# A transformer layer on eight cores: the down projection by seven Strassen products instead of eight block products

## What was changed

The down projection is cut in pairs of 128 output rows, pairs of token blocks of 512 and pairs of blocks of h rows. One step d (64 of them, as before one weight piece of 4096 columns each) computes the seven products of a 2x2 block product over 8 matmuls each: 56 matmuls a step. What enters them besides the raw weight blocks and h blocks is:

- four sums of weight blocks, computed by VectorE for each piece (`d_sums`); ScalarE now subtracts the 128;
- four differences of h blocks (T1 to T4), computed by VectorE in the 128 steps (`h_diffs`) and stored to DRAM beside three of the h blocks: seven blocks for four. SyncE loads them back as tiles of 1 MB in eleven buffers, seven for each of the eight phases.

A phase covers a quarter of the 8192 h rows and one half of the tokens; within it the eight pairs of output rows follow each other. The results are therefore gathered in sixteen f32 accumulators in SBUF (128x1024) by VectorE's adds from PSUM; in the first phase of a half ScalarE writes three of them. The final parts (silu, times s, plus x, store; 1024 columns each, two for each step) come in steps 25 to 32 of each half's 32, behind the products of the next step; the addition of x of every second part is on Pool, which also issues the loads of x and s (two buffers each) and of the weights (three buffers). The scratch for the attention output is laid out otherwise.

```diff
+ND = 64
+HBLK = {"T2": 0, "B11": 1, "T1": 2, "T3": 3, "B21": 4, "B22": 5, "T4": 6}
+NTB = 11
+def dstep(d):
+    return d // 32, (d // 8) % 4, d % 8
+PARTS = {d: [] for d in range(ND + 1)}
+for _h in range(2):
+    for _i, _qs in enumerate([[0, 1], [2, 3], [4, 5], [6, 7], [8, 9], [10, 11], [12, 13],
+                              [14, 15]]):
+        PARTS[25 + 32 * _h + _i] += [(_h, _q) for _q in _qs]
...
-    y_scr = nc.dram_tensor("y_scr", [4, 128, 16, 512], BF16, kind="Internal").ap()
+    y_scr = nc.dram_tensor("y_scr", [4, 16, 128, 512], BF16, kind="Internal").ap()
...
 SyncE
+        for b in range(9):
+            load_tb(e, b)
         e.wait_ge(S["c_mm"], 64)
+        for b in range(9, 56):
+            if b >= NTB:
+                ph, j = (b - NTB) // 7, (b - NTB) % 7
+                e.wait_ge(S["d_mm"], 7 * (8 * ph + 7) + j + 1)
+            load_tb(e, b)
...
 Pool
+        for d in range(ND):
+            if 1 <= d and d + 2 < ND:
+                e.wait_ge(S["d_mm"], 7 * d)
+                load_wd(e, d + 2)
+            if d == 24:
+                load_xs(e, 0, 0)
+                load_xs(e, 0, 1)
+            for part in PARTS[d]:
+                pool_part(e, *part)
+        for part in PARTS[ND]:
+            pool_part(e, *part)
+    def pool_part(e, half, q):
+        if on_pool(half, q):                     # q % 2 == 1
+            add_x(e, half, q)
+        g = 16 * half + q + 2
+        if g < 32:
+            load_xs(e, g // 16, g % 16)          # waits for part g - 2
...
 VectorE
+    def h_diffs(e, n):
+        k2, mt, half, up = step(n)
+        b = 2 * k2 + half
+        b11, b22, b12, b21 = (hs[4 * half + i] for i in range(4))
+        e.tensor_tensor(b11[:], b12[:], b11[:], OP.subtract).then_inc(S["h_t"], 1)
+        e.tensor_tensor(b12[:], b22[:], b12[:], OP.subtract).then_inc(S["h_t"], 1)
+        e.tensor_tensor(b22[:], b22[:], b11[:], OP.subtract).then_inc(S["h_t"], 1)
+        e.tensor_tensor(b21[:], b21[:], b22[:], OP.subtract).then_inc(S["h_t"], 1)
...
+            if n >= 4 and n % 4 < 2:
+                h_diffs(e, n - 2)
             for u in late(n):
                 row_max(e, u)
...
+        for d in range(ND):
+            half, ph, rp = dstep(d)
+            c1, c2 = acc[2 * rp], acc[2 * rp + 1]
+            y, x, z = DY[d % 2], DX[d % 2], DZ[d % 2]
+            if ph:
+                e.tensor_tensor(c1[:, 512:1024], y[:], c1[:, 512:1024], OP.add)   # after product 1
+            e.tensor_tensor(c1[:, 512:1024], x[:], c1[:, 512:1024], OP.add)       # after product 2
+            if ph:
+                e.tensor_tensor(c2[:].rearrange("p (b t) -> p b t", b=2),
+                                x[:, None, :].to_broadcast([128, 2, 512]),
+                                c2[:].rearrange("p (b t) -> p b t", b=2), OP.add)
+            e.tensor_tensor(c2[:, 512:1024], z[:], c2[:, 512:1024], OP.add)       # after product 3
+            e.tensor_tensor(c2[:, 512:1024], y[:], c2[:, 512:1024], OP.add)       # after product 4
+            if d + 1 < ND:
+                d_sums(e, d + 1, True)
+            if ph:
+                e.tensor_tensor(c1[:, 0:512], x[:], c1[:, 0:512], OP.add)         # after product 5
+            if d + 1 < ND:
+                d_sums(e, d + 1, False)
+            e.tensor_tensor(c1[:, 512:1024], z[:], c1[:, 512:1024], OP.add)       # after product 6
+            e.tensor_tensor(c2[:, 0:512], y[:], c2[:, 0:512], OP.add)             # after product 7
+            for part in PARTS[d]:
+                combine(e, *part)
+        for part in PARTS[ND]:
+            combine(e, *part)
+    def d_sums(e, d, first):
+        if first:
+            e.tensor_tensor(z1, a21, a22, OP.add).then_inc(S["d_sum"], 1)
+            e.tensor_tensor(z2, z1, a11, OP.subtract).then_inc(S["d_sum"], 1)
+        else:
+            e.tensor_tensor(z3, a11, a21, OP.subtract).then_inc(S["d_sum"], 1)
+            e.tensor_tensor(z4, a12, z2, OP.subtract).then_inc(S["d_sum"], 1)
+    def combine(e, half, q):
+        g = 16 * half + q
+        e.wait_ge(S["e_g"], g + 1)
+        e.wait_ge(S[f"xs_ld{g % 2}"], 32 * (g // 2 + 1))
+        e.tensor_tensor(acc[q][:], acc[q][:], sv[g % 2][:], OP.mult).then_inc(S["e_sg"], 1)
+        if not on_pool(half, q):
+            add_x(e, half, q)
...
 TensorE
-        for q in range(64):
-            ...
-                for il in range(8):
-                    for b in range(8):
-                        m = down_mm(e, q, il, b)
+        for d in range(ND):
+            w, z = wd[d % 3], wz[d % 2]
+            y, x, zp = DY[d % 2], DX[d % 2], DZ[d % 2]
+            e.wait_ge(S["d_sum"], 4 * d + 2)
+            bank_free(e, d, "d_y3", 0)
+            down_product(e, d, y, z, 1, "T2", True)
+            bank_free(e, d, "d_x2", 1)
+            down_product(e, d, x, w, 0, "B11", True)
+            bank_free(e, d, "d_z2", 2)
+            down_product(e, d, zp, z, 0, "T1", True)
+            e.wait_ge(S["d_sum"], 4 * d + 3)
+            e.wait_ge(S["d_y1"], d + 1)
+            down_product(e, d, y, z, 2, "T3", False)
+            e.wait_ge(S["d_xa"], d + 1)
+            e.wait_ge(S["d_x1"], d + 1)
+            down_product(e, d, x, w, 1, "B21", False)
+            e.wait_ge(S["d_sum"], 4 * d + 4)
+            e.wait_ge(S["d_z1"], d + 1)
+            down_product(e, d, zp, z, 3, "B22", False)
+            e.wait_ge(S["d_y2"], d + 1)
+            down_product(e, d, y, w, 3, "T4", False)
```

More of the change, by code:

```diff
@@ L39 @@
     + [f"wp_ld{r}" for r in range(8)] + [f"s_st{r}" for r in range(4)]
-    + [f"hT_ld{r}" for r in range(8)] + [f"wd_ld{r}" for r in range(4)]
-    + [f"xs_ld{r}" for r in range(4)] + [f"o_st{r}" for r in range(4)]
+    + [f"tb_ld{r}" for r in range(11)] + [f"wd_ld{r}" for r in range(3)]
+    + [f"xs_ld{r}" for r in range(2)] + [f"o_st{r}" for r in range(4)]
 )
@@ L212, in build_program @@
     YC = [at(f"YC{c}", (64, 80, 32, 96)[YORD.index(c)], 8192, BF16) for c in range(4)]
[L214 to L219, removed]
+    TR = [at(f"TR{r}", (0, 8, 16, 24, 48, 56, 112, 120, 196, 32, 40)[r], 4096, BF16)
+          for r in range(NTB)]
+    wd = [at(f"wd{r}", (128, 176, 160)[r], 4096, F16) for r in range(3)]
+    wz = [at(f"wz{r}", (136, 168)[r], 4096, F16) for r in range(2)]
+    acc = [at(f"acc{r}", 64 + 4 * r if r < 12 else 144 + 4 * (r - 12), 1024, F32)
+           for r in range(16)]
+    sv = [at(f"sv{r}", 184 + 2 * r, 1024, BF16) for r in range(2)]
+    xs = [at(f"xs{r}", 188 + 4 * r, 1024, F32) for r in range(2)]
     tp = [bank(f"tp{r}", 2 * r, 2, F16) for r in range(2)]
@@ L228, in build_program @@
     c_ps = [bank(f"c_ps{r}", r, 1) for r in range(8)]
-    d_ps = [bank(f"d_ps{r}", r, 1) for r in range(8)]
-    hT3 = hT[:].rearrange("p (i t) -> p i t", i=NIC)
+    DY = [bank(f"DY{r}", (5, 0)[r], 1) for r in range(2)]
+    DX = [bank(f"DX{r}", (7, 1)[r], 1) for r in range(2)]
+    DZ = [bank(f"DZ{r}", (6, 2)[r], 1) for r in range(2)]
     def xcol(cc, t0, n):
@@ L274, in sync_program @@
             if n >= 1 and step(n - 1)[3]:
-                for i in range(4):
-                    store_h(e, n - 1, i)
+                for blk in ("B11", "B22", "B21"):
+                    store_h(e, n - 1, blk)
+            if n >= 5 and n % 4 in (1, 2):
+                for blk in ("T1", "T3", "T2", "T4"):
+                    store_h(e, n - 3, blk)
             if n in (32, 64, 96):
@@ L282, in sync_program @@
         store_y(e, NS - 2)
-        for i in range(4):
-            store_h(e, NS - 1, i)
+        for blk in ("B11", "B22", "B21"):
+            store_h(e, NS - 1, blk)
         e.wait_ge(S["p4"], NS)
@@ L291, in sync_program, with load_tb @@
         load_yc(e, YORD[3])
+        for n in (NS - 2, NS - 1):
+            for blk in ("T1", "T3", "T2", "T4"):
+                store_h(e, n, blk)
         for r in range(8):
-            e.wait_ge(S[f"h_st{r}"], 16 * 32)
+            e.wait_ge(S[f"h_st{r}"], 16 * (32 if r % 4 == 2 else 64))
         e.wait_ge(S["c_mm"], 16)
[L295 to L301, removed]
-        e.wait_ge(S["c_mm"], 64)
[L303 to L321, removed]
+        for b in range(9):
+            load_tb(e, b)
+        e.wait_ge(S["c_mm"], 64)
+        for b in range(9, 56):
[3 more added lines that the diff above has]
+            load_tb(e, b)
+    def load_tb(e, b):
+        ph = b // 7
+        e.dma_start(TR[b % NTB][:], h_scr[ph // 4, ph % 4, b % 7]
+                    ).then_inc(S[f"tb_ld{b % NTB}"], 16)
     def load_qp(e, b):
@@ L439, in gpsimd_program, with load_wd, part_done, load_xs @@
             load_wp(e, cb)
[L440 to L444, removed]
-        for r in range(4):
-            e.wait_ge(S[f"o_st{r}"], 16 * 16)
+        e.wait_ge(S["c_mm"], 48)
+        load_wd(e, 2)
+        for d in range(ND):
[9 more added lines that the diff above has]
+            pool_part(e, *part)
+        for r in range(4):
+            e.wait_ge(S[f"o_st{r}"], 16 * 8)
+    def pool_part(e, half, q):
[4 more added lines that the diff above has]
```

(107 more changed lines are left out.)

158 lines of the change are left out of this document (78 added, 80 removed).

## The computation

```python
x = L0_attn_x                                   # [8, 2048, 2048] f32
xn = _layernorm(x, axis=-1)
s = _L0_attn_ref(xn, Wq, Wk, Wv, Wp)            # causal, 16 query heads, 4 kv heads, RoPE
# FFN with int32 weights, dequantised as (w - 128) * scale[:, None]
g = jnp.einsum('bsh,ih->bsi', xn, Wg)           # Wg, Wu: [8192, 2048]
u = jnp.einsum('bsh,ih->bsi', xn, Wu)
h = jax.nn.silu(g) * u
d = jnp.einsum('bsi,hi->bsh', h, Wd)            # Wd: [2048, 8192]
x = x + s * _silu(d)
```

## Baseline

| | |
|---|---|
| time, median of 3 runs | 3393.05 us |
| time of the profiled execution | 3396.76 us |
| its span (slowest core) | 3394.9 us |
| spans of the eight cores | 3372.0 to 3394.9 us |
| PE busy | 3285.3 us (97%) |
| DVE / ACT / POOL busy | 1794.9 (53%) / 1001.6 (30%) / 266.6 us (8%) |
| last matmul ends at | 3383.2 us of the span |
| Pool, one f32 add of 128x512 (qq<-qq,s) | 1340 ns |
| PE idle in the 128 steps ahead of the PV products, for the transposed probabilities | 28.8 us |
| PE idle ahead of the down projection's matmuls | 4.2 us |

### One profiled run, no edit

How to read it: one execution, slowest core, us unless ns; L and a number is a source line. 1 busy time by engine, 2 the same in 40 slices (tenths; PEclk the granted TensorE clock), 3 DMA queues, 4 the chain that set the end, 5 groups by cost and what they waited for, 6 DMA issues and landing times.

```text
span 3394.9 us, 49322 instructions; the slowest of 8 cores (3372.0 to 3394.9 us)
## 1 busy us (share of the span) xinstructions
PE 3285.3 (97%) x16064; PEld 1546.3 (46%) x16064; DVE 1794.9 (53%) x2937; ACT 1001.6 (30%) x1667; POOL 266.6 (8%) x300
## 2 busy tenths in 40 slices
PE   5999999999999999999999999969999999999998
PEld 3444444444444444444444444434444444444443
DVE  4588666777667776667785668732112112111221
ACT  4400135455444455344544354520000000000000
POOL 0000011110111011111101110100000000000000
PEclk9999999999999999999999999989999999999999
DMA  8345345556545666445654556588376459955662
GB/s 223 102 89 89 63 79 99 103 113 120 109 89 101 105 126 119 91 89 115 111 110 104 97 104 112 109 158 225 89 193 139 84 127 209 242 120 118 142 137 56
DMA packets 486936, 408.16 MB, mean 120 GB/s; under 512 B 376608, under 2 KB 427808, under 8 KB 467744
## 3 DMA queue, kind: packets, MB, share of 16 engines
q0 software_dynamic: 24192, 155.20, 27.6%
q1 hardware_dynamic: 431008, 213.98, 27.0%
q10 hardware_dynamic: 31488, 35.83, 3.1%
HBM read 409.12 MB, written 79.69 MB: 144 GB/s over the span
## 4 chain that ended last, share of the span: by engine, by line
PE 80%; DMA 7%; DVE 5%; ACT 4%; issue 3%; SPq 0%; ACTq 0%; DVEq 0%; POOL 0%; POOLq 0%
PE d_ps L989 24%; PE Y_ps L923 15%; PE X_ps L923 10%; PE Z_ps L923 10%; PE jb L897 8%; PE c_ps L981 6%; DMA PT<-E 3%; PE sc L941 3%; DVE nm L547 3%; PE o_ps L958 3%; ACT E L767 2%; PE jb L916 2%; DMA wd<-dw 1%; DMA wk<-wk 1%; ACT L767 1%
## 5 line engine op out<-in xcount | busy, mean ns | idle before, releaser
L989 PE MATMUL d_ps<-hT,wd 128*128 128x512 bf16 x4096 | 885.9, 379 | 4.2 <-ACT gg L870 2.7
L989 PEld LDWEIGHTS d_ps<-hT,wd 128*128 128x128 bf16 x4096 | 400.9, 98 | 489.0 <-issue 7.0
L923 PE MATMUL X_ps<-XC,raw 128*128 128x512 f16 x2048 | 485.5, 380 | 6.2 <-DVE qst L514 3.7
L923 PE MATMUL Y_ps<-T,ws 128*128 128x512 f16 x2048 | 484.8, 380 | 2.6 <-DVE rr L627 2.6
L767 ACT ACTIVATE E<-sc,nm 128x1024 bf16<-128x1024 f32 (+7 forms) x384 | 329.9, 862 | 374.3 <-DVE nm L551 184.8
L689 DVE TENSOR_SCALAR wd<-wd 128x4096 bf16<-128x4096 bf16 x64 | 78.0, 1226 | 566.5 <-DMA wd<-dw 566.5
L547 DVE TENSOR_REDUCE nm<-sc 128x1 f32<-128x1024 f32 (+7 forms) x384 | 337.0, 906 | 64.5 <-PE sc L944 33.4
L923 PEld LDWEIGHTS X_ps<-XC,raw 128*128 128x128 f16 x2048 | 195.1, 98 | 226.5 <-issue 9.8
L923 PEld LDWEIGHTS Y_ps<-T,ws 128*128 128x128 f16 x2048 | 194.6, 98 | 223.8 <-issue 6.1
L424 POOL TENSOR_TENSOR qq<-qq,s 128x512 f32<-128x512 f32 x128 | 171.5, 1340 | 1452.4 <-DVE qq L637 1452.4
L870 ACT ACTIVATE gg<-d_ps,ds_c 128x512 f32<-128x512 f32 x64 | 43.9, 687 | 745.4 <-PE d_ps L989 672.4
(11 more groups left out here) (71 smaller groups left out, 2841.5 us busy)
## 6 DMA issues: line engine op xcount, KB each, us to landing
wd<-dw POOLq DMA_DIRECT2D x64, 1024.0 KB, 11.0
raw<-gw POOLq DMA_DIRECT2D x32, 1024.0 KB, 8.9
raw<-uw POOLq DMA_DIRECT2D x32, 1024.0 KB, 8.8
h_scr<-hs SPq DMA_DIRECT2D x256, 128.0 KB, 3.1
hT<-h_scr SPq DMA_DIRECT2D x16, 2048.0 KB, 23.6
xr<-x SPq DMA_DIRECT2D x16, 1024.0 KB, 12.6
xs<-xT SPq DMA_DIRECT2D x32, 512.0 KB, 10.0
out<-oo ACTq DMA_DIRECT2D x64, 256.0 KB, 10.7
```

What stands on the lines that cost most here:

```text
L923: i = e.matmul(ps[:], w[:, blk * 1024 + cc * 128:blk * 1024 + cc * 128 + 128], x[:, cc * 512:cc * 512 + 512], start=(first and cc == 0), s ...
L989: return e.matmul(d_ps[b][:], wd[q % 4][:, il * 512 + hl * 128: il * 512 + hl * 128 + 128], hT[:, ic * 1024 + jl * 512:ic * 1024 + jl * 51 ...
```

## A guess before measuring

TensorE was taken to bound the rewritten down projection. Terms -111 + 40 (parts) + 15 (end) + 10 (128 steps) + 8 (phases) = -38 gave about 3353 us, range 3308 to 3395.

## Measured

Run time went up by 1.6%.

| | before | after |
|---|---|---|
| median of the runs | 3392.56 us | 3445.16 us |
| ratio after : before | | 1.0161, 95% interval 1.0138 to 1.0184 |
| span of the profiled execution, core 3 | 3394.9 us | 3442.5 us |
| spans of the eight cores | 3372.0 to 3394.9 us | 3405.5 to 3442.5 us |
| PE busy | 3285.3 us (97%) | 3207.2 us (93%) |

(1) The addition of the first Y product to s is the first instruction of every step on VectorE (L627 before, L708 after). The starts of these 128 instructions give the length of each step; the additions at L797 do the same for the 64 steps of the down projection.

What follows compares the result with a forecast made beforehand.

Steps and rivals of the forecast that it cites:

- Seven products for eight save 111 us: Down projection: 3584 matmuls instead of 4096 at 216 ns remove 111 us from TensorE's path, if nothing makes it wait.
- Differences and stores in the 128 steps, "plus 10": 128 steps: 256 differences of some 0.4 us each and 192 more stores delay row maxima and transposes a little, 10 us.
- VectorE needs 14.5 us, 15 us a step, 40 us: Down projection, steps 25 to 32 of each half: parts and loads make steps 15 us; 14 steps lose 40 us.
- 9.4 to 10.7: Plain down-projection step: VectorE's adds and weight sums take 9.4 us, about 10.7 with gaps, hidden within 12.1 us.
- 10.0 and 10.7 us: Steps with final parts: a load of x takes 10.0 us to land, a weight piece 10.7.
- Changes of phase, "plus 8": Down projection: loads of h tiles where phases change add 8 us.
- The end, "plus 15": Behind the last product: multiplications, two Pool additions and a load of x take about 27 us instead of 11.6, plus 15.
- The other side, "about 3430 us": Down projection: late weights or serial adds cost 2 us in all 64 steps, 128 us; slower by over 2%: 0.07.

## Afterwards

### Why the kernel became slower, and the forecast was wrong

**The main cause, shown.** The change puts four subtractions of h blocks (0.43 us each, 2.1 us together) on VectorE directly in front of the row maximum of the attention scores, 64 times. In the steps whose attention rows are longer than 1024, a row takes both PSUM buffers of scores, so the next scores wait for its exponential, which waits for the row maximum. TensorE's wait for the exponential rose from 12.5 to 68.8 us, its clock fell after some of these waits, and the 128 steps took 1894.5 us instead of 1826.5. With nothing changed but the order, the four subtractions behind the row maximum, the same stretch took 1826.1 us, the wait was 12.4 us, and the kernel ran at 0.9984 (0.9961 to 1.0008) of the time before. These 68 us are more than the 47.6 by which the profiled span grew: with the order put right the change is even, and not the gain of 1.2% that was forecast.

**Seven products for eight save 111 us: right for what TensorE issues.** A plain step of 56 matmuls takes 12.1 us, and 44 of the 63 intervals between steps are just that. Everything that VectorE adds there (eight additions from PSUM, four weight sums) is hidden, as forecast. But the down projection got shorter by 33.2 us only, from 890.1 to 856.9.

**Differences and stores in the 128 steps, "plus 10": the step that failed.** It was sized by the quantity of work and "a little" delay, and not by what stands behind the instructions on VectorE. It measured +68. Neither the quantity nor the stores were at fault: with the subtractions left out and every store kept, the stretch took 1826.1 us on the same core, no less than with them in the right place. That the short rows (up to 1024 columns) lost nothing with the same added work, at most 0.9 us in eight steps, says the same. About 56 of the 68 us are the added wait. Most of the rest is the clock: the matmuls of the Y product, in front of which the scores stand, were busy for 497.4 us instead of 484.8. In one place eight of them took 3.07 us instead of 1.89 after a wait of 2.14 us, and the granted clock in them was 0.50, the lower of TensorE's two levels, 1.2 GHz. The Trainium skill, "TensorE: Matmul & The Clock Gate", section "HAM oscillation — how this bites in real kernels", describes the same thing for waits on DMA, where idle time is paid for a second time as throttled matmuls. This trace agrees, with a wait for ScalarE in place of one for a DMA; the share of it here is small, some 12 of the 68 us.

**Steps with final parts, "VectorE needs 14.5 us, 15 us a step, 40 us": the second step that failed. The place was right, the engine wrong, and the size too small.** The final parts (silu, times s, plus x, store) come in the last eight steps of each half of the tokens. The nine intervals between steps around those of the first half took 165.8 us at the median of the cores, 57 more than nine plain ones, and the last six 90.4, 18 more. VectorE's own work did not set this. It is busy for 66 us in 100 in a plain stretch, 8.0 us a step where the forecast had 9.4 to 10.7: the weight sums ran in 0.68 to 0.69 us each, since Pool's additions, beside which they had been measured, are not there. Two parts add three operations of 1.22 us, which makes 11.7 us and not 14.5. With the loads of x and s left out and all of VectorE's work kept, several such steps took 12.5 us.

What set them was loads that came late. The DMA engines were busy for 95% and 96% of two stretches of 80 us, and a weight piece landed 17.5 us after its issue instead of 10 to 11; and it was issued 10 to 16 us after its buffer was free, because in Pool's queue it stands behind the additions and loads of the parts. With x and s not loaded, the weight loads were still 7 to 13 us late, but landed in 11.0 us, and 38 of the 57 us came back. With the weight load put ahead of the parts it was in time, but only 2 us came back (163.5): VectorE then waited 33.3 us for s instead of 15.6. With all loads kept, the weight load ahead and VectorE not waiting for x and s, the first seven of the nine intervals took 106.3 us, beside 121.3 as changed, 97.4 without the loads and 84.7 for plain ones; on the two cores on which all weight loads of that stretch were in time they took 97.2 and 93.2. How much the traffic costs apart from these two waits is open. So is the share of each cause in the last two of the nine, where seven h tiles come in as well: there that run, too, had late weight loads, since Pool now waited for x and s. The Trainium skill, "DMA: Bandwidth & Descriptors", section "Issuing engines are not separate DMA queues", says that transfers started by different engines run on the same 16 DMA engines and interleave. The profile agrees: from 2880 to 3040 us the three busiest queues held 65.7%, 17.8% and 11.7% of the time of the core's 16 DMA engines. The forecast had named these loads and both of their landing times, but took the landing times of a less busy stretch, 10.0 and 10.7 us, for fixed, and did not ask when Pool would issue the weight load.

In the last six intervals the same two waits explain 12 of the 18 us. The late weight load and the wait for x and s hide each other: 90.4 us as changed, 89.5 with the wait gone, 86.2 with the weight load ahead, 78.2 with both, and 78.0 with no loads at all. Traffic alone costs nothing there. Where the remaining 6 us come from was not tested.

**Changes of phase, "plus 8": about right for those that stand alone.** On core 3 two of them took 9.3 us more than plain steps, on core 1 five took 16.3, and on three of the eight cores they cost 1.4 us at most. Why the cores differ is open. The change of phase at the middle is part of the nine intervals above; without the loads of x and s the interval from there took 19.1 us at the median of the cores, 7 more than a plain one.

**The end, "plus 15": right.** It measured +12.3 us, from 11.7 to 24.0, in the chain that was forecast. The last load of x waits for Pool's addition of two parts earlier, then come the multiplication, 2.33 us on Pool, and the store.

**The other side, "about 3430 us".** The forecast gave it 7 in 100, by a mechanism that did not occur: steps slowed by 2 us in all 64 through late weights or serial adds. The kernel got to 3445 us in another way. The range, to 3395 us, was too narrow: the weighing of the other side dealt only with the stage that was rewritten, and not with the stage that only got some more instructions.

In sum, for the profiled core: -111 + 78 in the down projection (forecast 48: 40 for the parts, 8 for the phases; 78 is what is left of 890.1 - 856.9 = 33.2 against 111), +68 in the 128 steps (forecast 10), +12 at the end (forecast 15). The forecast's own sum, -38 us, gives 3355 us from 3393.05 and not 3353; nothing hangs on these 2 us. Left open is how the loss in the nine intervals splits among h tiles, stores and weight pieces, and whether parts spread over more steps would give it back; neither was run.

### What to carry to other kernels

Price an instruction that is added to an engine with slack by what stands behind it in that engine's order, and by whose buffer is freed last: 2.1 us in front of a row maximum, 64 times, cost 68 us, the same work behind it nothing. When a change concentrates loads in a stretch, add up the DMA share of that stretch before taking landing times from a quieter one. And where two waits could each hide behind the other, take both away in one run before saying that neither matters, and look in its trace whether the edit put a new wait in their place: when VectorE no longer waited for x and s, Pool did, for 71 to 104 us on a core.

### What the runs showed of the hardware that was not expected

- A two-input VectorE operation of 1024 f16 elements takes 0.68 to 0.69 us alone, and 1.57 us when Pool's 512-element f32 addition runs at the same time (which then takes 1.58 instead of 1.26): so in 32 of the 64 cases in the 128 steps. In the timeline of the changed kernel:

```profile
1306.26 1.58 POOL L436 TENSOR_TENSOR qq<-qq,s 128x512 f32<-128x512 f32 x1 [16.63 <-DVE qq L718]
1306.82 1.57 DVE L595 TENSOR_TENSOR ws<-ws,raw 128x1024 f16<-128x1024 f16 x1
```

  A mean of 1.12 us, taken from a stage where Pool adds, was therefore too high for a stage where it rests. The Trainium skill, "SBUF — State Buffer", section "SBUF: two separate sides", describes a pair of SBUF ports that VectorE with two SBUF inputs and GpSimd hold in turn, each for a whole instruction; the two rows fit that.
- In a stretch with a DMA share of 0.95 and 0.96 a load of 1 MB issued from Pool took 17.5 us at the median to land, in one with 0.85 and 0.70 it took 11.0 us.
